# An attention-and-FFN kernel on one core: a new order of the row pipeline, the weight preparation spread over its steps

**Profile.** One profiled execution on the slowest core, in us unless ns is written; L12 is line 12 of the kernel. 1 busy time (PEld: TensorE's weight loads), 2 busy tenths in 40 slices (PEclk: granted clock), 3 DMA queues, 4 the chain that ended last, 5 costly groups with the idle time before them and its releaser, 6 DMA issues.

```text
span 515.7 us, 7880 instructions
## 1 busy us (share of the span) xinstructions
PE 385.0 (75%) x2512; PEld 280.2 (54%) x2512; DVE 428.3 (83%) x738; ACT 319.5 (62%) x529; POOL 90.3 (18%) x109
## 2 busy tenths in 40 slices
PE   1689788794989999752799998798985000499997
PEld 0468677684978888642444443343432000388886
DVE  4384959899798889896699999799999999968783
ACT  0224338682678579555733334499999699876840
POOL 2211320644063352644000000000000100000000
PEclk9999959597799799695799999999999555599999
DMA  7950302021222243302000000000000200004435
GB/s 207 351 167 2 111 13 97 28 83 43 82 83 84 83 125 86 121 1 81 0 2 0 0 0 0 1 0 0 0 0 1 81 0 1 0 15 150 137 108 163
DMA packets 29086, 32.31 MB, mean 63 GB/s; under 512 B 1496, under 2 KB 27736, under 8 KB 28032
## 3 DMA queue, kind: packets, MB, share of 16 engines
q1 hardware_dynamic: 28528, 31.43, 19.1%
q10 hardware_dynamic: 528, 0.52, 0.3%
HBM read 23.49 MB, written 8.45 MB: 62 GB/s over the span
## 4 chain that ended last, share of the span: by engine, by line
DVE 30%; PE 29%; issue 22%; ACT 12%; DMA 2%; POOL 2%; DVEq 1%; ACTq 1%; SPq 0%; POOLq 0%
PE psum L1012 11%; DVE arena L1422 5%; PE psum L902 4%; PE psum L915 4%; PE psum L892 3%; ACT arena L687 3%; ACT arena L659 3%; ACT arena L697 2%; DVE arena L1138 2%; ACT arena L611 2%; DVE arena L1252 2%; DVE arena L1206 2%; PE psum L858 2%; PE psum L869 1%; DVE arena L1318 1%
## 5 line engine op out<-in xcount | busy, mean ns | idle before, releaser
L987 PE MATMUL psum<-arena 128*128 x576 | 127.4, 382 | 12.5 <-ACT arena L659 8.9
L1012 PE MATMUL psum<-arena 128*128 128x256 f16 x576 | 65.7, 277 | 53.0 <-ACT arena L758 52.3
L987 PEld LDWEIGHTS psum<-arena 128*128 128x128 f16 x576 | 56.7, 98 | 82.9 <-issue 18.6
L1012 PEld LDWEIGHTS psum<-arena 128*128 128x128 f16 x576 | 56.6, 100 | 62.3 <-issue 52.7
L659 ACT ACTIVATE arena<-psum 128x1024 f32 (+1 forms) x48 | 48.8, 1017 | 41.3 <-PE psum L987 41.3
L611 ACT ACTIVATE arena<-arena 128x64 f32<-128x64 f32 x128 | 44.1, 427 | 4.4 <-DVE arena L1285 4.0
L902 PE MATMUL psum<-arena 128*128 128x65 f32 x256 | 37.4, 295 | 8.6 <-DVE arena L1206 8.6
L588 ACT ACTIVATE arena<-arena 128x128 f32<-128x128 f32 x128 | 39.9, 388 | 5.2 <-POOL arena L442 5.1
L902 PEld LDWEIGHTS psum<-arena 128*128 128x128 f32 x256 | 35.2, 213 | 9.9 <-DVE arena L1206 9.9
L496 POOL PARTITION_ALL_REDUCE arena<-arena x4 | 2.7, 680 | 198.4 <-DVE arena L1516 76.8
L915 PE MATMUL psum<-arena 128*128 128x130 f32 x192 | 33.2, 326 | 0.6 <-DVE arena L1219 0.5
(11 more groups left out here) (164 smaller groups left out, 741.6 us busy)
## 6 DMA issues: line engine op xcount, KB each, us to landing
arena<-m_rows SPq DMA_DIRECT2D x8, 1024.0 KB, 4.8
arena<-in_ctx SPq DMA_DIRECT2D x32, 128.0 KB, 2.9
h_rows<-arena SPq DMA_DIRECT2D x8, 512.0 KB, 3.5
arena<-h_rows SPq DMA_DIRECT2D x8, 512.0 KB, 4.7
out_y<-arena SPq DMA_DIRECT2D x7, 512.0 KB, 3.2
arena<-in_x SPq DMA_DIRECT2D x1, 2048.0 KB, 13.9
arena<-in_x SPq DMA_DIRECT2D x1, 1024.0 KB, 6.0
arena<-in_L_ffn_w_gate SPq DMA_DIRECT2D x1, 768.0 KB, 7.8
```

Of the source, the lines that this page charges most:

```text
L987: last = nc.tensor.matmul(psum[:, m, :], wT[:, wp, k, m * P:(m + 1) * P], xs[:, xp, k, ds(tb * S, S)], start=n == 0, stop=n == 3 * KH - 1)
L1012: last = nc.tensor.matmul(psum[:, 2 * p + c // 2, (c % 2) * H:(c % 2 + 1) * H], os_[:, 2 * p + op, t * S + c * P:t * S + (c + 1) * P], wdT ...
```

**Timings so far.**

| | us |
|---|---|
| median of three runs | 519.0 |
| profiled execution, its own time / span | 517.57 / 515.7 |
| PE matmul busy / weight load busy | 385.0 (75%) / 280.2 (54%) |
| DVE busy | 428.3 (83%) |
| ACT busy | 319.5 (62%) |
| POOL busy | 90.3 (18%) |

**Computes.**

```python
def _mlstm_parallel(qh, kh, vh, ig, fg, eps=1e-06):
    log_f = jax.nn.log_sigmoid(fg)
    pcs = pad(cumsum(log_f, axis=-1))
    log_D = where(tril, pcs[..., :, None] - pcs[..., None, :], -inf) + ig[..., None, :]
    max_log_D = max(log_D, axis=-1)
    C = einsum('bhsd,bhtd->bhst', qh, kh) / sqrt(dh) * exp(log_D - max_log_D)
    normalizer = maximum(abs(C.sum(axis=-1)), exp(-max_log_D))
    return einsum('bhst,bhtd->bhsd', C / (normalizer + eps), vh)
def act_qdq(x):                       # 16 bits, one scale for the whole tensor
    scale = maximum(max(abs(x)) / 32767, 1e-12)
    return clip(round(x / scale), -32768, 32767) * scale
def lpbq_dequant(w):                  # 4 bits, one scale for each 32 weights
    s = maximum(max(abs(wb), axis=-1) / 7, 1e-12)
    return clip(round(wb / s), -8, 7) * s
def ffn(x):
    x = act_qdq(x)
    up, gate = act_qdq(x @ deq(w_up).T), act_qdq(x @ deq(w_gate).T)
    sig = fixed_qdq_u16(sigmoid(gate))
    o = act_qdq(act_qdq(gate * sig) * up)
    return o @ deq(w_down).T
x = x + headnorm(mlstm(layernorm(x), ctx_1024, ctx_1024, gates))
x = x + ffn(layernorm(x))
```

**Modification.**

1. Order: the lists of all engines are written anew. A row's last stage becomes `at(6)`, where it was `at(7)`, the send of its running maxima goes through `at(2)` and the loads of the context one stage later.
2. Weights: the maxima of blocks, the rounding, the values and the low halves are cut by matrix and put at points of steps 2 to 6; the transposes and the copies of their results out of PSUM (nine each) go into steps 5 to 9, through the banks of the row pipeline. Work is the same, but for the maxima over partitions.
3. Maxima of weights and of x2: a transpose on TensorE, a reduction of one line, and a matmul with ones in place of GpSimd's reduction.
4. x normalised on ScalarE (`ln1_apply`), with a bias made on VectorE (`ln1_bias`).
5. After it: the first block of x2 is quantised alone; the first third of the gates is quantised ahead of the flag, and ScalarE does the other two thirds; ScalarE takes magnitudes of the product's first two blocks, which VectorE did.

```diff
             def step(t, at):
-                if t >= NCTX:
-                    load_ctx(at(0))
-                store_h(at(6))
-                send_m(at(1))
-                spread_m(at(1))
+                send_m(at(2))
+                if t >= NCTX + 1:
+                    load_ctx(at(1))
+                spread_m(at(2))
+                store_h(at(5))
...
         def _(pool):
...
-            def weight_maxima():
-                pool.wait_ge(s["w_max_ready"], 1)
-                pool.partition_all_reduce(pw2[:, 0:3], tmx[:, 0:3], P, RMAX).then_inc(s["w_max_all"], 1)
-                pool.wait_ge(s["w_max_all"], 1)
...
-            def weight_high():
+            def weight_high(w):
                 act.wait_ge(s["w_amp"], 1)
-                act.wait_ge(s["w_values"], 3)
-                for w in range(3):
-                    cols = slice(w * FT * H, (w + 1) * FT * H)
-                    nc.scalar.activation(w_hi[:, cols], w_nat[:, cols], ACT.Copy, scale=amp[:, w:w + 1])\
-                        .then_inc(s["w_high"], 1)
-
-
-            def weights_out(first, end):
-                for n in range(first, end):
-                    act.wait_ge(s["w_tr"], n + 1)
-                    nc.scalar.activation(w_parts[n], psum16[:, n % 2, :], ACT.Copy)\
-                        .then_inc(s["w_tr_out"], 1)
+                act.wait_ge(s["w_values"], w + 1)
+                cols = slice(w * FT * H, (w + 1) * FT * H)
+                nc.scalar.activation(w_hi[:, cols], w_nat[:, cols], ACT.Copy, scale=amp[:, w:w + 1])\
+                    .then_inc(s["w_high"], 1)
+
+            def weights_out(n):
+                act.wait_ge(s["w_tr"], n + 1)
+                nc.scalar.activation(w_parts[n], psum[:, T0 + n % 2, :].bitcast(F16), ACT.Copy)\
+                    .then_inc(s["w_tr_out"], 1)
...
+            def ln1_apply(r, i):
+                if r is None:
+                    return
+                need(act, "ln1_bias", r.b + 1)
+                need_all(act, "qtr", KH, r.b)
+                for c in (2 * i, 2 * i + 1):
+                    last = nc.scalar.activation(q_nat[:, c, :], r.x(c), ACT.Identity, scale=rs1[r.b % 4][:, c:c + 1],
+                                                bias=nb1[r.b % 4][:, c:c + 1])
+                last.then_inc(s[f"ln1_out{i}"], 1)
...
+                ln1_apply(at(1), 1)
                 if t == 5:
-                    weight_high()
...
-                    weights_out(0, 9)
+                    weights_out(0)
+                decay(at(3), 2)
+                ln1_apply(at(1), 0)
+                if t == 5:
+                    weights_out(1)
+                if t == 5:
+                    weight_high(2)
+                x2_out(at(6), 1)
+                state_out(at(3), 2)
...
+                if t == 3:
+                    weight_high(0)
...
+            def gates16_first(t):
+                nc.scalar.activation(gq[:, 0, t * TW:(t + 1) * TW], gu[:, 0, t * TW:(t + 1) * TW], ACT.Copy,
+                                     scale=col(15)).then_inc(s["gq_first"], 1)
...
+            act.wait_ge(s["gq_first"], 1)
+            sigmoid(0, 0, 0)
...
             act.wait_ge(s["gate_scale"], 1)
...
+            gates16_first(1)
+            act.wait_ge(s["gq_first"], 2)
+            sigmoid(0, 0, 1)
+            evacuate(0, 0, "mm_up", "up_out")
+            gates16_first(2)
+            act.wait_ge(s["gq_first"], 3)
+            evacuate(0, 1, "mm_up", "up_out")
+            sigmoid(0, 0, 2)
+            gates16(1)
+            evacuate(0, 2, "mm_up", "up_out")
+            sigmoids(1, 1)
+            gates16(2)
...
             act.wait_ge(s["p_ready"], 3 * (B - 1))
-            p_sizes(0)
+            for tb in range(2):
+                for h in range(2):
+                    p_sizes(tb, h)
             act.wait_ge(s["up_scale"], 1)
-            for tb in range(B):
+            up_sizes(0)
+            for tb in range(1, B):
                 up_sizes(tb)
                 if tb + 1 < B:
                     if tb + 1 == B - 1:
                         act.wait_ge(s["p_ready"], 3 * B)
-                    p_sizes(tb + 1)
...
-            def turn_weights():
-                pe.wait_ge(s["w_split"], 3)
-                need(pe, "prob_ready", NC * B)
...
+            def turn_weights(n):
+
+                w = n // 3
+                pe.wait_ge(s["w_split"], w + 1)
+                refill(T0 + n % 2, "w_tr_out", n + 1)
+                nt, width = (FT, H) if w < 2 else (KH, FF)
+                for j in range(8):
+                    m = (n % 3) * 8 + j
+                    part = w_lo if m >= KH * FT else w_hi
+                    k, t = (m % (KH * FT)) // nt, (m % (KH * FT)) % nt
+                    from_ = w * FT * H + t * width + k * P
+                    last = nc.tensor.transpose(psum[:, T0 + n % 2, :].bitcast(F16)[:, j * P:(j + 1) * P],
+                                               part[:, from_:from_ + P], ident16)
+                last.then_inc(s["w_tr"], 1)
+
+            def max_turn():
+
+                pe.wait_ge(s["w_max_steps"], 1)
+                refill(T0, "w_max_steps", 2)
+                nc.tensor.transpose(psum[0:3, T0, 0:P], tmx[:, 0:3], ident).then_inc(s["w_max_turns"], 1)
+
+            def max_spread():
+                pe.wait_ge(s["w_max_steps"], 2)
+                refill(T0, "w_max_steps", 3)
+                nc.tensor.matmul(psum[:, T0, 0:3], ones[0:3, :], tmx[0:3, 0:3], start=True, stop=True)\
+                    .then_inc(s["w_max_turns"], 1)
...
             def step(t, at):
...
+                if t == 6:
+                    turn_weights(1)
+                states(at(4), 2)
+                if t == 6:
+                    turn_weights(2)
+                if t == 7:
+                    turn_weights(4)
...
+                gates(at(2))
+                if t == 3:
+                    max_turn()
+                scores(at(3), 0)
+                if t == 6:
+                    turn_weights(3)
+                if t == 3:
+                    max_spread()
+                gates_tr(at(2))
+                states(at(3), 1)
+                x2_turn(at(6), 0)
+                intra(at(3), 0)
+                if t == 5:
+                    turn_weights(0)
...
+            pe.wait_ge(s["xmax_steps"], 1)
+            nc.tensor.transpose(psum[0:1, SM, 0:P], col(0), ident).then_inc(s["xmax_turns"], 1)
+            pe.wait_ge(s["xmax_steps"], 2)
+            nc.tensor.matmul(psum[:, SM, 256:257], ones[0:1, :], sc[0:1, 50:51], start=True, stop=True)\
+                .then_inc(s["xmax_turns"], 1)
...
+            def weight_max(w):
+                if w == 0:
+                    dve.wait_ge(s["w_in"], 48)
+                cols, blk = blocks_of(w)
+                cw.mark(V.tensor_reduce(bmax[:, blk], w_nat[:, cols].rearrange("p (n e) -> p n e", e=WBLOCK), AX,
+                                        ALU.max, apply_absolute_value=True))
+
             def weight_scales():
-                dve.wait_ge(s["w_in"], 48)
-                wv = w_nat.rearrange("p (n e) -> p n e", e=WBLOCK)
-                cw.link(V.tensor_reduce(bmax, wv, AX, ALU.max, apply_absolute_value=True))
+                cw.wait()
                 cw.link(V.tensor_scalar(bmax, bmax, 1.0 / WQMAX, MIN_SCALE, ALU.mult, ALU.max))
-                V.reciprocal(binv, bmax)
-
-                cw.link(V.tensor_reduce(tmx[:, 0:3], bmax.rearrange("p (w n) -> p w n", n=n1), AX, ALU.max))
-                V.tensor_scalar(tmx[:, 0:3], tmx[:, 0:3], WQMAX, None, ALU.mult).then_inc(s["w_max_ready"], 1)
+                V.tensor_reduce(tmx[:, 0:3], bmax.rearrange("p (w n) -> p w n", n=n1), AX, ALU.max)\
+                    .then_inc(s["w_max_steps"], 1)
+                cw.link(V.reciprocal(binv, bmax))
+
+            def max_row():
+                dve.wait_ge(s["w_max_turns"], 1)
+                cw.link(V.tensor_reduce(pw2[0:3, 0:1], psum[0:3, T0, 0:P], AX, ALU.max))
+                V.tensor_scalar(tmx[0:3, 0:3], ident[0:3, 0:3], pw2[0:3, 0:1], WQMAX, ALU.mult, ALU.mult)\
+                    .then_inc(s["w_max_steps"], 1)
...
-                dve.wait_ge(s["w_max_all"], 1)
+                dve.wait_ge(s["w_max_turns"], 2)
+                V.tensor_copy(pw2[:, 0:3], psum[:, T0, 0:3]).then_inc(s["w_max_steps"], 1)
+                dve.wait_ge(s["w_max_steps"], 3)
...
-            def ln1_apply(r, i):
+            def ln1_bias(r):
                 if r is None:
                     return
                 need(dve, "ln1_rstd", r.b + 1)
-                need_all(dve, "qtr", KH, r.b)
+                need_all(dve, "ln1_out", 2, r.b - 3)
                 mean, _ = of_pairs(st1[r.b % 4])
-                for c in (2 * i, 2 * i + 1):
-                    last = V.tensor_scalar(q_nat[:, c, :], r.x(c), mean[:, c:c + 1], rs1[r.b % 4][:, c:c + 1],
-                                           ALU.subtract, ALU.mult)
-                last.then_inc(s[f"ln1_out{i}"], 1)
```

(184 more changed lines are left out.)

203 lines of the change are left out of this document (82 added, 121 removed).

**Effect.** The edit saved 5.1% of the run time.

The kernel after takes 494.14 us in the median (491.46 to 496.3), against 518.88 for the kernel before on the same chips: a ratio of 0.949 (95% interval 0.945 to 0.954), faster by 25 us. The profiled execution has a span of 489.7 us against 515.7, so 26.0 us are to be found in the traces.

The account below looks back on a forecast made before the run. VectorE was taken as fullest in steps with weight work, TensorE as limiting plain ones, VectorE as pacing the gate stage. Gains 10 + 8 + 6 + 2 = 26 us took 519 to 493 us, range 476 to 508.

Parts of the forecast that it names:

- Behind the rows: From the rows' end through the gate stage: transposes out of the way, VectorE still quantising all of x2 first; 6 us.
- The rows: Row pipeline: 10 us from weight work cut by matrix plus 8 us from normalising x on ScalarE.
- Blocks of weight work: Steps carrying weight work: blocks of about 6 us let other engines run dry; cut by matrix, 10 of 23 us back.
- The normalisation: Row pipeline: x on ScalarE takes 15.4 us off VectorE, bias returns 1.4; TensorE limits plain steps; 8 us over eight rows.
- The two add up: Row pipeline: the 10 us of the cut weight work and the 8 us of the normalisation counted as a sum.
- First gates and product: First gates and the product's magnitudes, behind the rows: perhaps 2 us more.
- The other side: Row steps: ScalarE's normalisation and nine weight copies hold up other engines; eleven steps grow 2.5 us, about 538 us; slower 0.08.

**Why the prediction was right, and where its steps were not.**

**The main cause.** The kernel takes 494.1 us instead of 518.9 because VectorE, on which all the weight quantisation stands, no longer holds up the row pipeline: x is normalised on ScalarE, and the weight work is cut into pieces at points of the new lists where the other engines have something to do. In the traces the rows end 17.7 us earlier, and in the three intervals between scans (one scan of running maxima for each row) that held the weight work VectorE's idle time falls from 13.5 to 3.4 us and TensorE's from 17.6 to 5.3. Each half of this is shown by its undoing: with the normalisation back on VectorE the kernel took 505.1 us, with the weight work back in blocks 504.1. With both undone and the new order left, the rows ended at 243.9 us against 244.5 before: the new order by itself gives the rows nothing, and the 512.3 us of that kernel come from behind the rows. But the moves need lists that are arranged for them: in the old order both together gained 10 us (511.5 us, ratio 0.981), in the new one 18. Behind the rows the weight transposes are out of the way, and the gate projection starts 3.8 us behind the last row instead of 11.0; with the transposes put back there the kernel took 500.1.

**The rows, 18 us forecast, 17.7 found.** The forecast took two terms, 10 for the cut blocks and 8 for the normalisation, and added them. The total held, but that it came within 0.3 us is in part luck: the intervals that held the weight work gave 22.0 us, and the three behind them, which were to gain as well, took 6.8 back. The steps:

- *Blocks of weight work make the other engines run dry; cut up, they give back 10 of 23 us.* The mechanism is in the trace: with both moves undone in the new lists, TensorE stood idle for 5.17 us behind a block of 5.64 us of VectorE. Putting the blocks back cost 10 us; cut with x still normalised on VectorE the work gained 7 in the new lists (512.3 to 505.1). In the *old* lists, cut at three points of each step, it gained only 4 (517.1, ratio 0.992).
- *The normalisation is worth 8 us, since TensorE limits the plain steps.* The size held in the new lists: undoing the move cost 11 us, and with the weight work in blocks it gained 8 (512.3 to 504.1); in the old lists it gained 6 (514.1, ratio 0.989). VectorE is rid of 12.6 us (15.4 less 2.8 for the bias that it makes for ScalarE, for which 1.4 was forecast). The place was wrong in part. The plain steps, those without weight work, were to gain, and three of them take 69.7 us where they took 62.9; in the old lists the move left them at 64.5 and took 5.3 us off those with weight work (85.1 to 79.8). There VectorE was the busiest engine (71.7 us of 85.1, TensorE 67.5), in the plain ones TensorE (59.0 of 62.9). In the kernel after both kinds need the move: with it undone the first take 5.6 us more and the plain ones 5.5.
- *The two add up.* Within either order they nearly do: 4 and 6 us and together 10 in the old one, 7 and 8 and together 18 in the new one, where the difference of 3 is less than the runs can tell. What the sum left out is the order: it gives the rows nothing alone, and with it the two moves give 18 instead of 10. The plan of a pipeline and the places of the pieces in it are one thing: three places a step in the old lists are not the best that the old order could have, so "order" here includes where the pieces stand.

**Behind the rows, 6 us forecast, 6.6 found.** The forecast was that the gate projection starts earlier, and that VectorE's passes over x2 and the gates pace the stage all the same. The projection starts 7.2 us closer to the last row, and 6.6 of these arrive at the end of the gate stage. This step held. With the transposes back behind the rows the projection started 12.8 us behind the last row, so they are the main part; the maximum by way of TensorE (2.0 us, by GpSimd 3.65) and the first block quantised alone were not tried by themselves.

**First gates and product, 2 us forecast, 1.8 found.** The stages from the maximum of the up projection to the end, with the product's magnitudes in part on ScalarE, gave 1.9 us (1.1 and 0.8). The rounding of the first gates ahead gave nothing, the stage of the up projection takes 77.6 us (before 77.4): VectorE's work on it starts 2.1 us closer to the gates' maximum (5.3 us behind its end, 7.4 before), and then waits 2.00 us (before 0.56) for ScalarE's copy of the first up values (L678), ahead of which ScalarE now has a rounding of gates (L699) and a second sigmoid (L705). Timelines of VectorE before, VectorE after and ScalarE after (start us, us, engine, line):

```profile
330.70 0.69 DVE L1480 TENSOR_SCALAR arena<-arena 128x1024 uint16<-128x1024 f32 x1 [0.91 <-ACT arena L697]
331.95 1.22 DVE L1486 TENSOR_REDUCE arena<-arena  x1 [0.56 <-ACT arena L659]
```

```profile
304.39 0.69 DVE L1606 TENSOR_SCALAR arena<-arena 128x1024 uint16<-128x1024 f32 x1 [0.22 <-DVE arena L1597]
...
307.09 1.22 DVE L1612 TENSOR_REDUCE arena<-arena  x1 [2.00 <-ACT arena L678]
```

```profile
303.38 1.15 ACT L699 ACTIVATE arena<-arena 128x1024 int16<-128x1024 f32 x1
304.67 1.15 ACT L705 ACTIVATE arena<-arena 128x1024 f32<-128x1024 int16 x1
305.72 1.00 ACT L678 ACTIVATE arena<-psum 128x1024 f32<-128x1024 f32 x1
```

**The other side.** The way to a loss that the prediction took most seriously was that ScalarE, given the normalisation (17.1 us) and nine weight copies (1.0 us each), holds up the other engines, so that all eleven steps grow by 2.5 us. The plain intervals did grow, by 2.3 us each, but not through that load as far as the runs show: with x normalised on VectorE they were longer still (75.2 us for three), with neither move but the new order they took 68.8, and with the weight transposes and their copies behind the rows 69.5. Each is one execution. What in the new lists makes plain steps longer stays open.

**What was not forecast: the clock.** In the kernel before TensorE's granted clock falls from 1.00 to about half (means of 0.51 to 0.55) behind each of three blocks, and between the second and the last scan it is 0.83 in the mean; in the kernel after it is 0.93. The Trainium skill (TensorE: Matmul & The Clock Gate, "HAM oscillation — how this bites in real kernels") says that a gap in TensorE's work lets its clock fall to half, so that the work behind the gap starts slowly; the trace agrees. But with matmuls that nobody reads put into the three idle times the old kernel's clock was 0.91 and the kernel took 514.6 us, a gain of 1.0% (0.4 to 1.6%): the clock is the smaller part of the blocks' price. The larger is VectorE's own work: the intervals with weight work are 22.3 us longer than the plain ones there, with 15.5 us more of it by the busy times.

**What stays open.** No run shows why the two moves are worth 10 us in the old lists and 18 in the new ones. That no move can fill VectorE's waits while the lists hold up another engine is only argued.

**What to carry to other kernels.**

Side work in a row pipeline costs its own time on its engine plus the waits of all engines behind it in their lists, so find, in the windows view, the engine that is busiest in just those steps, cut the work there, and take other work off that engine. Arrange the lists for it as well: in the old lists the two moves gave 4 and 6 us and together 10 here, in lists written for them 7 and 8 and together 18. Preparation that is needed only behind a barrier (weight transposes) belongs ahead of it, inside stages where its engines have room. A throttled clock beside a stall is a suspicion, not a cause: fill the stall and time it before counting on it (here that gave 1% of the time, the change 5%).

**What was not expected of the hardware.**

- Through three fillers TensorE's mean granted clock between the second and the last scan rose from 0.83 to 0.91 for 1.0% of the time of the kernel (0.4 to 1.6%). The three intervals with the stalls lost 4.9 us together, and the next three gave 2.1 back.
- The same VectorE instruction took different times: the rounding of a matrix of 128x1536 2037 ns in the mean in the old kernel (two of three took 2.18 us, one 1.75) and 1748 in the new, also when it was put back into a block there. What makes the difference was not tried.
- One line's maximum by transpose, a reduction of one partition and a matmul with ones was there 2.0 us behind the last row, with GpSimd's reduction 3.65 us.
